# Response matrix from eight copies of its row, second stack over two queues, input product two rounds later

**Profiler page.** How to read it: one execution, slowest core, us unless ns; L and a number is a source line. 1 busy time by engine, 2 the same in 40 slices (tenths; PEclk the granted TensorE clock), 3 DMA queues, 4 the chain that set the end, 5 groups by cost and what they waited for, 6 DMA issues and landing times.

```text
span 865.5 us, 13126 instructions
## 1 busy us (share of the span) xinstructions
PE 793.5 (92%) x4368; PEld 460.0 (53%) x4368; DVE 580.9 (67%) x834; ACT 529.6 (61%) x916; POOL 379.3 (44%) x521
## 2 busy tenths in 40 slices
PE   8589999988999899998999899998999979999995
PEld 6256555555555555555555465565555645555441
DVE  4296886955589467885668647795668847578730
ACT  3235776655666466765676646665667646667764
POOL 5243754551444533553435514454335433335442
PEclk9769999998999899999999989998999989999997
DMA  9701101131110311102211111111211011112100
GB/s 273 73 2 39 34 19 31 31 87 29 35 38 14 86 36 38 35 7 64 60 38 39 32 56 37 38 38 38 84 41 38 8 55 38 38 38 62 39 2 25
DMA packets 32339, 39.30 MB, mean 45 GB/s; under 512 B 8385, under 2 KB 18407, under 8 KB 32272
## 3 DMA queue, kind: packets, MB, share of 16 engines
q1 hardware_dynamic: 31262, 36.94, 16.4%
q10 hardware_dynamic: 818, 1.12, 1.4%
q0 software_dynamic: 192, 0.39, 0.2%
HBM read 8.18 MB, written 4.19 MB: 14 GB/s over the span
## 4 chain that ended last, share of the span: by engine, by line
PE 61%; DVE 15%; issue 11%; POOL 9%; ACT 1%; DMA 1%; SPq 1%; POOLq 0%; DVEq 0%; ACTq 0%
PE PS L415 32%; PE SB L540 10%; DVE mx L968 10%; PE PS L570 7%; PE PS L465 5%; POOL acc L1022 5%; PE TB L554 4%; POOL xl L1119 2%; POOL yl L1127 2%; DVE ys L824 1%; PE PS L431 1%; DVE xl L856 1%; DMA kst<-qkl 1%; DVE th L994 1%; PE PS L427 1%
## 5 line engine op out<-in xcount | busy, mean ns | idle before, releaser
L968 DVE TENSOR_REDUCE mx<-SB 128x2 f32<-128x1024 f32 x256 | 313.0, 1223 | 213.2 <-PE SB L540 212.5
L1022 POOL TENSOR_TENSOR acc<-acc,mt 128x256 f32<-128x256 f32 x320 | 248.3, 782 | 265.2 <-ACT mt L617 176.0
L754 ACT ACTIVATE Pt<-TB 128x1024 f32<-128x1024 f32 x256 | 262.4, 1025 | 43.5 <-PE TB L554 40.9
L617 ACT ACTIVATE mt<-PS,cpad 128x256 f32<-128x256 f32 x256 | 107.4, 470 | 92.5 <-PE PS L415 90.7
L540 PE MATMUL SB<-kst,qst 48*128 48x512 f32 x512 | 130.1, 505 | 26.7 <-DVE mx L968 20.7
L570 PE MATMUL PS<-Pt,V 128*17 128x512 f32 x1024 | 136.4, 605 | 1.1 <-ACT Pt L754 1.1
L540 PEld LDWEIGHTS SB<-kst,qst 48*128 48x128 f32 x512 | 48.4, 186 | 136.2 <-DVE mx L968 78.0
L415 PE MATMUL PS<-weh,xTh 128*128 128x512 f32 x256 | 110.7, 433 | 1.2 <-DVE xTl L837 1.0
L554 PE MATMUL TB<-qst,kst 50*128 50x512 f32 x512 | 105.4, 407 | 4.0 <-ACT Pt L754 3.7
L415 PE MATMUL PS<-wel,xTh 128*128 128x512 f32 x256 | 101.7, 397 | 0.0
L415 PE MATMUL PS<-weh,xTl 128*128 128x512 f32 x256 | 101.2, 395 | 0.0
(11 more groups left out here) (144 smaller groups left out, 1184.0 us busy)
## 6 DMA issues: line engine op xcount, KB each, us to landing
qst<-qkh SPq DMA_DIRECT2D x126, 64.0 KB, 2.2
kst<-qkh SPq DMA_DIRECT2D x126, 64.0 KB, 2.2
out<-acc SPq DMA_DIRECT2D x8, 512.0 KB, 2.8
qst<-qkl SPq DMA_DIRECT2D x63, 64.0 KB, 2.2
kst<-qkl SPq DMA_DIRECT2D x63, 64.0 KB, 2.2
acc<-in_x SPq DMA_DIRECT2D x7, 512.0 KB, 3.9
Bt<-in_wexp SPq DMA_DIRECT2D x2, 512.0 KB, 7.3
raw<-in_wexp SPq DMA_DIRECT2D x2, 512.0 KB, 9.3
```

The source lines that it names most:

```text
L617: return e.activation(mt[:, item % NM, :], P, ACT.Copy, scale=scale)
L754: e.activation(Pt[:, T % NP, :, :], TB[:, :, :], ACT.Exp, scale=0.25).then_inc(s_ex, 1)
L968: e.tensor_reduce(mx[:, g % 2, 0:2, 4 * jj + a], SB[:, :, :], AX.X, ALU.max).then_inc(s_mx, 1)
L1022: e.tensor_tensor(v, v, mt[:, item % NM, :], ALU.add).then_inc(s_mt, 1)
```

**Timings so far.**

| what | before |
|---|---|
| median of 3 runs | 863.49 us (862.06 to 867.47) |
| profiled execution | 867.34 us, its span 865.5 us |
| TensorE (PE) busy | 793.5 us, 92% |
| VectorE (DVE) busy | 580.9 us, 67% |
| ScalarE (ACT) busy | 529.6 us, 61% |
| GpSimd (POOL) busy | 379.3 us, 44% |
| mean granted TensorE clock | 0.953 |

**Task.**

```python
xn = layernorm(x)
# state-space part
u = xn @ W_in + b_in                       # (8, 512, 512)
u = causal_depthwise_conv(u, conv_w, 4) + conv_b
At = tanh(A)                               # (16, 16)
def step(h, u_t):
    h = At @ h + u_t * Bp
    return h, Cp @ h + Dp[0] * u_t
y = silu(scan(step, 0, u)) @ W_out + b_out
# attention part, 16 heads of 16
q, k, v = split(xn @ W_qkv + b_qkv)
att = softmax(q @ k.T / 4) @ v
# mixture part, the two largest of 8 gates
gate = softmax(xn @ W_gate + b_gate)
moe = sum over the top 2 of gate_e * (xn @ W_experts[e] + b_experts[e])
out = x + y + att + moe
```

**Modification.**

- The product that gives the response row gives 128 equal rows instead of one, and `kprow` holds 128.
- The one transfer on ScalarE's queue that filled `Rraw` becomes eight of 16 partitions each, from rows 0, 16, ..., 112: four on the sync queue, four on GpSimd's.
- The second stack (group 1) is issued right behind the first, one half on the sync queue, one on GpSimd's; the load of the third batch's input comes after the four row transfers.
- In GpSimd's round the low input parts come first, one round later than before; unit Z is planned no sooner than XH + 5 instead of XH + 3.

```diff
--- before.py
+++ after.py
@@ -76,7 +76,7 @@
         if kind == "B":
             return after(("G", 0, 0), 3)
         if kind == "Z":
-            return max(xh[b] + 3, 4) if b in xh else END
+            return max(xh[b] + 5, 4) if b in xh else END
         if kind == "Y":
             t = after(("Z", b, 1), 1) if i == 0 else after(("Y", b, i - 1), 4)
             return max(t, after(("B", 0, 3), 1)) if b == 0 else t
@@ -128,7 +128,7 @@
         assert max(at["Q", b, 2], at["Q", b, 3]) < 32 * b + 11
         assert b == 0 or at["C", b - 1, 0] < at["V", b, 3] + 6
         assert b < 2 or at["M", b - 2, 15] < at["V", b, 3] + 6
-        assert b == 0 or xh[b - 1] + 3 < ln[b] + 5 and at["T", b - 1, 1] < ln[b] + 3
+        assert b == 0 or xh[b - 1] + 4 < ln[b] + 5 and at["T", b - 1, 1] < ln[b] + 3
 
     units, n, item, uses, frees, held = {}, 0, 0, [0] * 3, [0] * 3, [None] * 3
     used, free = [-9] * 3, [-9] * 3
@@ -226,7 +226,7 @@
             raw2 = start.enter_context(nc.sbuf_tensor("raw2", [128, 2, 512], F32))
             raw3 = start.enter_context(nc.sbuf_tensor("raw3", [128, 2, 512], F32))
             tiny = start.enter_context(nc.sbuf_tensor("tiny", [128, 4, 512], F32))
-            kprow = start.enter_context(nc.sbuf_tensor("kprow", [1, 768], F32))
+            kprow = start.enter_context(nc.sbuf_tensor("kprow", [128, 768], F32))
             halves = start.enter_context(nc.sbuf_tensor("halves", [128, 2, 256], F32R))
         xTh1 = sb("xTh1", [128, 2, 512], F32R)
         xTl1 = sb("xTl1", [128, 2, 512], F32R)
@@ -280,7 +280,7 @@
         G = sb("G", [128, 6, 4, 8])
         g4 = sb("g4", [128, 6, 4])
         cpc = sb("cpc", [16, 1])
-        dpc = sb("dpc", [1, 1])
+        dpc = sb("dpc", [128, 1])
 
         srow = tiny[0:1, 0:2, :].rearrange("p a c -> p (a c)")
         bwr = tiny[0:5, 2, :]
@@ -292,7 +292,7 @@
         am = ot[0:16, 128:160].rearrange("p (a c) -> p a c", a=2)
         Pm = ot[0:16, 192:256].rearrange("p (a c) -> p a c", a=2)
         V0 = th[0:16, :]
-        kp = kprow[0:1, :]
+        kp = kprow[:, :]
         Rraw = ys[:, :, :].rearrange("p a c -> p (a c)")[:, 0:640]
         onesf = ot[:, 0:1]
 
@@ -307,9 +307,9 @@
         s_x0 = [sem(f"x0_in{i}") for i in range(4)]
         s_x = [sem(f"x_in{i}") for i in range(3)]
         s_st = [sem(f"stack_in{i}") for i in range(3)]
-        s_st0 = sem("first_stack_in")
+        s_st0 = [sem(f"first_stack_in{i}") for i in range(2)]
         s_mr = [sem(f"max_rows_in{i}") for i in range(3)]
-        s_rr = sem("rraw_in")
+        s_rr = [sem(f"rraw_in{i}") for i in range(2)]
         s_bt, s_srs = sem("bias_rows_in"), sem("step_rows_in")
         s_br, s_be = sem("bias_raw_in"), sem("be_in")
         s_out = sem("stored")
@@ -357,7 +357,7 @@
         ]
         small = [
             (am[:, 0, :], A), (am[:, 1, :], AT_), (V0[:, 0:1], Bp.rearrange("(p o) -> p o", o=1)),
-            (cpc[:, :], Cp.rearrange("(p o) -> p o", o=1)), (dpc[:, :], Dp.rearrange("(p o) -> p o", o=1)),
+            (cpc[:, :], Cp.rearrange("(p o) -> p o", o=1)), (dpc[:, :], bass.AP(Dp.tensor, 0, [[0, 128], [1, 1]])),
             (bq[:, :], bqk), (bgb[:, :], bg), (cwc[:, :, :], cw),
         ]
         C_A, C_AT, C_BP, C_CP, C_DP, C_BQ, C_BG, C_CW = range(8)
@@ -378,7 +378,7 @@
             return s_gate[ON[name]], gate_count(b, name)
 
         def stacked(g):
-            return s_st[g % 3], 192 * (g // 3 + 1) - 96 * (g % 3 == 0)
+            return s_st[g % 3], 192 * (g // 3 + 1) - 96 * (g % 3 < 2)
 
         def max_rows(g):
             return s_mr[g % 3], 64 * (g // 3 + 1)
@@ -403,6 +403,12 @@
                         e.wait_ge(*freed("Q", b, 2 * half + w))
                     dst = slice(64 * h + 16 * k, 64 * h + 16 * k + 16)
                     e.dma_start(F(stack[dst, r, :, :]), F((qkl if k == low else qkh)[src, w, :])).then_inc(s, 16)
+
+        def shifted_rows(e, k, s):
+
+            src = kp[16 * k:16 * k + 1, :]
+            e.dma_start(Rraw[16 * k:16 * k + 16, :],
+                        bass.AP(src.tensor, src.offset + 128 - 16 * k, [[src.ap[0][0], 1], [-1, 16], [1, 640]])).then_inc(s, 16)
 
         block = ctx.enter_context(nc.Block())
 
@@ -501,7 +507,8 @@
                                          (wouth[:, 2 * half + k, :], woutl[:, 2 * half + k, :])) for k in range(2)],
                                     start=(half == 1))
                 elif u.kind == "G":
-                    e.wait_ge(s_rr, 16)
+                    e.wait_ge(s_rr[0], 64)
+                    e.wait_ge(s_rr[1], 64)
                     e.wait_ge(s_pc, 2)
                     for c, (lo, n, r) in enumerate(((0, 512, 128), (128, 384, 128), (256, 256, 128), (384, 128, 128))):
                         ins = e.matmul(P[0:1, lo:lo + n], onesf, Rraw[:, r:r + n], start=(c == 0), stop=(c == 3))
@@ -533,8 +540,8 @@
                     e.wait_ge(s_mx, t)
                 if t % 8 == 0:
                     e.wait_ge(*stacked(g))
-                if t == 0:
-                    e.wait_ge(s_st0, 96)
+                if t in (0, 8):
+                    e.wait_ge(s_st0[t // 8], 96)
                 for h in range(2):
                     rows = slice(64 * h, 64 * h + 48)
                     ins = e.matmul(SB[:, h, :], qst[rows, g % 3, jj, 128 * a:128 * a + 128], kst[rows, g % 3, jj, :],
@@ -599,7 +606,8 @@
                         if (u.kind, u.i) == ("V", 3):
                             e.wait_ge(s_kv, 17)
                             e.wait_ge(s_c[C_CP], 16)
-                            e.matmul(TB[0:1, 1, :], cpc[:, :], V0[:, :], start=True, stop=True).then_inc(s_kr, 1)
+                            e.matmul(TB[:, 1, :], cpc[:, 0:1].to_broadcast([16, 128]), V0[:, :], start=True,
+                                     stop=True).then_inc(s_kr, 1)
                             idle_turns(4)
 
         @block.scalar
@@ -641,7 +649,8 @@
                         if g:
                             e.wait_ge(*stacked(g - 1))
                             if g == 2:
-                                e.wait_ge(s_st0, 96)
+                                e.wait_ge(s_st0[0], 96)
+                                e.wait_ge(s_st0[1], 96)
                         else:
                             e.wait_ge(s_c[C_BQ], 16)
                     m = 2 * w + half
@@ -771,15 +781,11 @@
                         if (u.kind, u.i) == ("V", 2):
                             e.wait_ge(s_kr, 1)
                             e.wait_ge(s_id, 3)
-                            e.copy(kp[:, 256:768], TB[0:1, 1, :]).then_inc(s_kp, 1)
+                            e.copy(kp[:, 256:768], TB[:, 1, :]).then_inc(s_kp, 1)
                             e.wait_ge(s_kp, 1)
                             e.wait_ge(s_c[C_DP], 16)
                             e.activation(kp[:, 256:257], kp[:, 256:257], ACT.Identity,
                                          bias=dpc[:, :]).then_inc(s_kp, 1)
-
-                            e.wait_ge(s_kp, 2)
-                            e.dma_start(Rraw, bass.AP(kp.tensor, kp.offset + 128, [[kp.ap[0][0], 1], [-1, 128], [1, 640]])
-                                        ).then_inc(s_rr, 16)
                 for b, d in y_read(t - 6):
                     y_hi(b, d)
                 for b, d in y_read(t - 4):
@@ -1101,8 +1107,17 @@
                 e.memset(wr[:, k:k + 1], float(8 - k)).then_inc(s_wr, 1)
             e.memset(V[:, :, :, :, 16:17], 1.0).then_inc(s_pc, 1)
             e.memset(onesf, 1.0).then_inc(s_pc, 1)
-            half_stack(e, 0, 1, s_st0)
+            half_stack(e, 0, 1, s_st0[0])
+            half_stack(e, 1, 1, s_st0[1])
+            e.wait_ge(s_kp, 2)
+            for k in range(4, 8):
+                shifted_rows(e, k, s_rr[1])
             for t in range(-1, END + 1):
+                for b in range(NB):
+                    a = t - XH[b] - 1
+                    if 0 <= a < 4:
+                        e.wait_ge(s_xh, 4 * b + a + 1)
+                        e.tensor_tensor(xln[:, a, :], xn[:, a, :], F(xhn[:, a, :]), ALU.subtract).then_inc(s_xl, 1)
                 for u in early(t) + late(t):
                     unit(u)
                 for b, name in gate_at(t, "POOL"):
@@ -1112,11 +1127,6 @@
                         e.wait_ge(s_ve, b + 1)
                         e.wait_ge(s_xn, 4 * b)
                         e.tensor_tensor(rs[:, :], ve[:, :], mhalf[:, :], ALU.pow).then_inc(s_rs, 1)
-                for b in range(NB):
-                    a = t - XH[b]
-                    if 0 <= a < 4:
-                        e.wait_ge(s_xh, 4 * b + a + 1)
-                        e.tensor_tensor(xln[:, a, :], xn[:, a, :], F(xhn[:, a, :]), ALU.subtract).then_inc(s_xl, 1)
                 if t in (1, 3, 5):
                     split(W_E[t // 2 + 1])
                 for b, d in y_read(t - 6):
@@ -1168,8 +1178,11 @@
             for w in (W_IN, W_E2, W_OUT, W_E3):
                 load_w(w)
             half_stack(e, 0, 0, s_st[0])
+            half_stack(e, 1, 0, s_st[1])
```

(4 more changed lines are left out.)

**Forecast.** After the start the kernel was taken as bound by TensorE, busy for 793.5 us, with most of the rest a few waits. 863.5 - 9 (start) - 16 (later batches) gave 838 us, range 829 to 851 us in 8 of 10 cases.

**Outcome.** Run time went down by 4.3%.

The changed kernel takes 829.21 us (median of 4 runs, 824.92 to 831.9) beside 865.48 us (median of 4) for the kernel before: a ratio of 0.957, 95% interval 0.950 to 0.964, so 36 us less. The prediction had 838 us, 25.5 us less. The profiled execution of the changed kernel took 831.9 us, its span is 830.1 us.

A forecast was written before the change was run, and what follows sets the result against it.

The forecast's parts named there:

- the one at the start behind the row's slow transfer: At the start: the 13.9 us row transfer holds the sync queue, so ScalarE waits for the second stack until 40.01 us.
- TensorE's waits for the low input part: In later batches: TensorE waits six times for GpSimd's low part, 20.0 us in all; the change should end this.
- 863.5 - 9 - 16: Whole kernel: the time before, less 9 us at the start and 16 us in later batches, given as 838 us.
- The later input product: Later batches: product two rounds later, low part first in GpSimd's round; 16 of the 20 us of waiting gained.
- what VectorE would take back: Later batches: some gain returns, as TensorE also waits 20.7 us for VectorE's maxima; 16 of 20 us counted.
- a little more: At the start: TensorE's clock was 0.70 and 0.64 of full at 30 to 50 us; a denser start could add gain.
- The start was put at 9 us: At the start: stack ahead of the row, row from eight partitions; first response product 9 us earlier.
- the first response product, expected at about 39.5 us: At the start: this product comes at about 39.5 instead of 48.14 us.
- ScalarE, expected to go on at about 29.5 us: At the start: ScalarE goes on at about 29.5 us, when its product is there, instead of 40.01 us.
- the source port of the row: Row transfer at the start: if the source's port set the 13.9 us, eight sources need an estimated 2 to 4 us.
- The feared other side: Start and later batches: eight transfers slow too, later product delays convolution against output products; 868 us, slower has chance 0.02.

The follow-up runs named there:

- the start's half alone: The changed kernel with the input product's planning and GpSimd's order as in the kernel before, so only the start is changed: 856.95 us, ratio 0.9882.

**Why the size was wrong and the direction right.**

The prediction named both waits that the change removes, the one at the start behind the row's slow transfer and TensorE's waits for the low input part in the later batches; it missed in one term of its sum. The sum itself, 863.5 - 9 - 16, is 838.5 and stands as 838. The fast end of the predicted range, 829 us, is 0.960 of 863.49; measured was 0.957, just past it.

1. The later input product was put at 16 us: 20.0 us of waiting, less what VectorE would take back. Alone it measured 28 us (838.47 against 866.47 us, ratio 0.9668, interval 0.9625 to 0.9711). This is the step that failed, and it failed twice in the same direction. Almost nothing came back: the waits for VectorE's maxima went from 20.7 to 19.6 us, and TensorE's idle time in all fell by 19.0 us. And a wait costs more than its length by the slow clock behind it, a term that the prediction put at nothing here. After TensorE had idled from 186.6 to 189.9 us the granted clock was 0.50 for the input product that followed, and a stretch at half clock stood behind each of the six waits, 31 us in all. With the waits gone the same 4368 products took TensorE 782.7 instead of 793.5 us. So the span of the trace is shorter by 19.0 us of idle and 10.8 us of slow work, and the medians by 28 us.

2. That the idle, and not the order of the work, lowers the clock was shown without moving anything: ten products of the unit matrix, written over afterwards, were put into each of the waits. They keep TensorE busy for 2.5 us of it. The kernel then took 858.41 instead of 866.99 us (ratio 0.9895, interval 0.9855 to 0.9935), and the other products took 800.7 - 17.2 = 783.5 us of TensorE's time, 10.0 less than before. Twenty such products, 4.73 us and so longer than any of the waits, kept the clock up behind all of them, but cost what they gave: 865.1 against 866.47 us, no difference. The Trainium skill, "TensorE: Matmul & The Clock Gate", section "Part 1: The HAM clock gate", says that the throttled clock is the default and that activity releases it, with two levels, 1.2 and 2.4 GHz. The traces agree as far as the idle goes: 0.50 followed it, and 1.00 came back after TensorE had worked without a break (busy for 3.09 of 3.10 us). They also have half clock where TensorE was at work before: 0.50 from 199.3 us in the kernel with ten filler products, behind a stretch in which it was busy for 4.82 of 6.30 us. What sets off these second stretches, of which the kernel before had three (14 of its 44 us at half clock), stays open.

3. The prediction saw half of this and used it in the wrong place. It read the low clock (0.70 and 0.64) of 30 to 50 us and allowed for "a little more" at the start, and asked nothing of the kind for six waits of up to 4.2 us in the batches. The row of clock digits had five eights behind the start, each in the slice of one of those waits or in the next.

4. The start was put at 9 us. Alone it measured 9.5 us (856.95 against 866.47 us, ratio 0.9882, interval 0.9839 to 0.9925), and the first response product, expected at about 39.5 us, stood at 38.60 us there and at 39.94 us with the whole change. This term held; the interval, 6.5 to 14 us, is wide. Single traces scatter at the start with the granted clock there: the first transposition of the gates, which comes after all of the start, was 10.0 us earlier with the start's half alone and 6.2 us earlier with the whole change, whose trace had a clock of 0.60 from 40 to 60 us. ScalarE, expected to go on at about 29.5 us, did so at 30.07 and 32.07 us.

5. What in the start gives it was put down to the source port of the row as well as to the queues. The slow source is real: with all eight transfers reading one partition they took 13.9 us again, at 26 to 28 GB/s, and TensorE waited 8.0 us for them. But that kernel took 830.57 us, ratio 0.9583, beside 0.957 for the whole change, and it still reached the first transposition of the gates 4.6 us earlier than the kernel before. So much of the start's gain is there without the eight sources, with the second stack issued ahead of the row and the transfers on two other queues. What the eight sources add lies between nothing and an estimated 5 us (the first response product stood at 43.98 us without them) and could not be told from the times. How much is the order and how much the queues was not tried. The Trainium skill, "SBUF — State Buffer", section "Door 1: The DMA port swizzle", has 16 ports that together move 435 GB/s, an estimated 27 GB/s each, and by its table the eight source rows reach four of them; the traces agree with the figure for one port (26 to 28 GB/s out of one partition), and the 3.7 us to landing out of eight rows, instead of 13.9, with more than one port at work.

6. The feared other side, slow transfers in spite of the split and new waits in the convolution and output products, did not come. The eight transfers took 3.7 us each, and the longest of TensorE's waits after are the old ones for VectorE's maxima, 16.5 us in all.

The main cause of the measured 36 us is thus the input product two rounds later: 28 us of it, alone and with GpSimd's order unchanged too (835.21 against 866.99 us, ratio 0.966). Some 9 to 10 us come from the start. The reordering in GpSimd's round does nothing that can be measured.

**What to carry to other kernels.**

Price a wait of TensorE by its length and by what the granted clock does behind it: look at the windows after the wait, not only at the list of waits. Here six waits of 2.2 to 4.2 us, 20.0 us in all, were worth 28 us. When such a wait can't be planned away, filler products that stay shorter than the wait win part of it back, and longer ones win nothing.

A slow transfer is worth removing for what queues behind it; once the stack was issued first, the same 13.9 us of the row cost TensorE 8.0 us of waiting at the start, but nothing that showed in a time known to some 7 us.

**What the runs showed of the hardware.**

- A granted clock of half followed each of six idles of 2.2 to 4.2 us, even where TensorE worked without a break from then on (0.50 from 189.9 us, busy for 3.09 of 3.10 us). With filler products in the idles these stretches went: all but one with 2.5 us of filling, all with 4.73 us.
- Half clock also came some 10 to 11 us behind the start of the input product in three batches (0.52 from 199.6 us), behind a stretch in which TensorE was busy for 4.93 of 6.60 us. Ten filler products in the wait ahead left it there (0.50 from 199.3 us), with twenty it was gone in that batch but stood in three others, and with the wait planned away it stood in three batches. The busy share alone does not tell: with the twenty TensorE was busy for 3.70 of 5.90 us from 198.1 us, and the clock stayed at 1.00.
- Eight transfers out of one SBUF partition, over two queues, are no faster together than the single one: 13.9 us for 320 KB. With eight source partitions each landed 3.7 us behind its issue.
